# A recurrent layer with sorted expert feed-forward on eight cores: other places for the gathered rows, an interleaved weight load, sort work moved, a fourth buffer set

**Profiler page.** One profiled execution on the slowest core, in us unless ns is written; L12 is line 12 of the kernel. 1 busy time (PEld: TensorE's weight loads), 2 busy tenths in 40 slices (PEclk: granted clock), 3 DMA queues, 4 the chain that ended last, 5 costly groups with the idle time before them and its releaser, 6 DMA issues.

```text
span 1569.4 us, 28474 instructions; the slowest of 8 cores (1537.2 to 1569.4 us)
## 1 busy us (share of the span) xinstructions
PE 1371.8 (87%) x8148; PEld 742.8 (47%) x8148; DVE 530.8 (34%) x872; ACT 646.3 (41%) x1062; POOL 447.8 (29%) x386
## 2 busy tenths in 40 slices
PE   2878999987888499999999999999999989889950
PEld 2434445534565266666666666644444434334420
DVE  2376877788220000000000000001643535435554
ACT  4577797532553144444444444410322222212222
POOL 2001111325341001010110100023554646456664
PEclk9999999998898699999999999999999989999985
DMA  9633343453569927482929456496455354453332
GB/s 175 176 81 108 95 131 125 92 97 102 145 105 151 153 70 133 102 156 62 182 60 217 98 119 145 111 249 210 147 201 200 112 197 131 178 188 121 113 111 98
DMA packets 113401, 213.73 MB, mean 136 GB/s; under 512 B 6376, under 2 KB 80240, under 8 KB 111216
## 3 DMA queue, kind: packets, MB, share of 16 engines
q0 software_dynamic: 59904, 109.60, 33.9%
q1 hardware_dynamic: 53360, 102.31, 20.6%
HBM read 193.02 MB, written 67.11 MB: 166 GB/s over the span
## 4 chain that ended last, share of the span: by engine, by line
PE 49%; DMA 20%; POOL 11%; issue 8%; DVE 6%; ACT 4%; DVEq 2%; ACTq 1%; POOLq 0%; SPq 0%; another core or an unknown queue 0%
PE bank L689 35%; DMA xu<-x,idx_u 12%; PE bank L601 8%; POOL yu L469 4%; DMA w<-w 3%; POOL yu L460 3%; POOL out L473 2%; POOL xnu L459 2%; PE bank L727 2%; DMA inter<-st 2%; ACT junk L784 2%; DVE s_sb L958 2%; DMA x_a<-x 1%; PE bank L669 1%; DMA x_b<-x 1%
## 5 line engine op out<-in xcount | busy, mean ns | idle before, releaser
L689 PE MATMUL bank<-xT,w 128*128 128x374 bf16 x3584 | 581.1, 324 | 33.0 <-DMA w<-w 27.2
L689 PEld LDWEIGHTS bank<-xT,w 128*128 x3584 | 351.7, 98 | 250.7 <-issue 42.0
L765 ACT ACTIVATE st<-bank,b1sel 128x374 f32 x448 | 256.8, 573 | 347.8 <-PE bank L689 343.6
L1226 DVE TENSOR_TENSOR yv<-bank,xnb 128x512 f32<-128x512 f32 x64 | 41.2, 686 | 781.0 <-PE bank L727 609.6
L727 PE MATMUL bank<-wo_sb,itA 128*128 128x512 bf16 x1024 | 234.3, 389 | 27.0 <-DVEq L1228 25.1
L727 PE MATMUL bank<-wo_sb,itB 128*128 128x512 bf16 x1024 | 227.4, 381 | 3.4 <-DMA itB<-inter 3.4
L727 PEld LDWEIGHTS bank<-wo_sb,itA 128*128 128x128 bf16 x1024 | 101.8, 100 | 155.5 <-issue 40.9
L413 POOL DMA_DIRECT2D w<-w x64 | 47.7, 779 | 397.4 <-PE bank L689 375.9
L727 PEld LDWEIGHTS bank<-wo_sb,itB 128*128 128x128 bf16 x1024 | 100.6, 98 | 125.6 <-issue 6.2
L896 ACT ACT_TABLE_LOAD x32 | 41.1, 1283 | 262.5 <-DVEq L1236 262.5
L398 POOL TENSOR_SCALAR f_sb<-f_sb 128x512 f32<-128x512 f32 x64 | 51.0, 796 | 302.2 <-ACT f_sb L829 302.0
(11 more groups left out here) (171 smaller groups left out, 1127.2 us busy)
## 6 DMA issues: line engine op xcount, KB each, us to landing
w<-w POOLq DMA_DIRECT2D x64, 512.0 KB, 21.8
inter<-st SPq DMA_DIRECT2D x32, 1024.0 KB, 10.2
itA<-inter SPq DMA_DIRECT2D x8, 2048.0 KB, 9.7
itB<-inter SPq DMA_DIRECT2D x6, 2048.0 KB, 14.7
x_a<-x SPq DMA_DIRECT2D x4, 2048.0 KB, 13.2
xnr<-xn SPq DMA_DIRECT2D x8, 1024.0 KB, 7.3
x_b<-x SPq DMA_DIRECT2D x4, 2048.0 KB, 12.9
ysr<-ytm SPq DMA_DIRECT2D x16, 512.0 KB, 6.0
```

Of the source, the lines that this page charges most:

```text
L689: ins = te.matmul(bank[W1BANKS[n % NWB]][:, 0:SW], w1k[s % 2][k][:, bass.ds(v, 128)], xT[:, (j * KC + k) * XS:(j * KC + k) * XS + SW], sta ...
L765: ins = sc.activation(st[row(c)][:, bass.ds(v, SW)], bank[W1BANKS[n % NWB]][:, 0:SW], AF.Gelu, bias=b1sel[:, j * IC + c:j * IC + c + 1])
L1226: v.tensor_tensor(yv[b][:, half * TT:(half + 1) * TT], bank[2 * (n % 4) + half][:, :], xnb[b][:, half * TT:(half + 1) * TT], OP.add)
```

**Old kernel.**

- median of 3 runs: 1591.59 us (1578.42 to 1642.41)
- the profiled execution: its time; its span: 1571.01 us; 1569.4 us (core 7, cores 1537.2 to 1569.4)
- PE / DVE / ACT / POOL busy: 87% / 34% / 41% / 29%
- stretches by the timeline of core 7: recurrent chunks to about 395 us; FFN1 388 to 1030; FFN2 1030 to 1513; last rows stored at 1569
- PE waits over the span: weights of a slice 27.2 us; FFN2 for VectorE 25.1 us
- DMA share, 400 to 460 / 460 to 540 us: 0.46 to 0.57 / 0.91 to 1.10
- granted clock, 1120 to 1500 us: 0.96 of full speed

**Reference program.**

```python
xn = layernorm(x)
# recurrent part
xr = rmsnorm(xn);  f = max(sigmoid(xr @ wf.T), 0.9);  v = xr @ wiw.T;  o = sigmoid(xr @ wow.T)
h_t = f_t * h_{t-1} + (1 - f_t) * v_t          # a state per head; its sum over the head's v is used
s = xn + o * h.sum(-1)
# feed-forward part with one expert per token
e = argmax(xn @ W_router)
y = gelu(xn @ W1[e] + b1[e]) @ Wo + bo + xn
out = x + s * silu(layernorm(y))
```

**Change tried.** The gathered rows get 14 tiles: 6, used once each, in place of `w1k[1][0..2]`, and 8 in turn in the region of `yfm`, `OFF_LO`; the first eight of those wait for the transposes of `yfm`. The eight loads of slice 1 are issued among the gathers (`ROWS_AT`: after gather 9 comes row block 3, and so on). The second half of the sort (`digits`, `places`, `blocks` for `idx_u`) runs on VectorE after the last chunk, its matmuls stand behind slot 2 (`do_S3`), and ScalarE copies both halves of `xT` for slots 1 to 3. The biases are made on GpSimd between its clamps of chunks 55 to 58. FFN2 gets four sets of gathered rows, and both halves of `it[1]` are loaded for the first time behind the stores and the replicated vectors.

```diff
@@ -36,11 +36,14 @@
-XG = 12
+XG = 14
+XE = 6
+NU = 4
...
+ROWS_AT = {9: 3, 13: 4, 16: 5, 19: 0, 22: 1, 25: 2, 28: 6, 31: 7}
@@ -72,7 +75,8 @@
-SORT_AT = {49: 1, 52: 2, 53: 3, 54: 4, 55: 5, 56: 6, 59: 7, 60: 8, 61: 9}
+SORT_AT = {49: 1, 52: 2, 53: 3, 54: 4, 55: 5, 56: 6, 59: 7}
+BIAS_AT = {55: 0, 56: 1, 57: 2, 58: 3}
...
@@ -176,7 +182,8 @@
-    xg = [place("xg%d" % i, [128, D], BF16, OFF_W1 + 32 * KB + 2 * KB * i) for i in range(XG)]
+    xg = [place("xg%d" % i, [128, D], BF16, OFF_W1 + 32 * KB + 2 * KB * i if i < XE else OFF_LO + 2 * KB * (i - XE))
+          for i in range(XG)]
@@ -204,9 +211,10 @@
-    xu = [place("xu%d" % b, [128, D], F32, OFF_XT + 48 * KB + 8 * KB * b) for b in range(3)]
-    xnu = [place("xnu%d" % b, [128, D], BF16, OFF_XT + 52 * KB + 8 * KB * b) for b in range(3)]
-    yu = [place("yu%d" % b, [128, D], BF16, OFF_XT + 54 * KB + 8 * KB * b) for b in range(3)]
+    off_u = [OFF_XT + 48 * KB + 8 * KB * b for b in range(3)] + [OFF_C]
+    xu = [place("xu%d" % b, [128, D], F32, off_u[b]) for b in range(NU)]
+    xnu = [place("xnu%d" % b, [128, D], BF16, off_u[b] + 4 * KB) for b in range(NU)]
+    yu = [place("yu%d" % b, [128, D], BF16, off_u[b] + 6 * KB) for b in range(NU)]
...
@@ -272,6 +280,10 @@
+        def xb(b):
+
+            return (b, 1) if b < XE else (XE + (b - XE) % (XG - XE), (b - XE) // (XG - XE) + 1)
@@ -350,22 +362,16 @@
-                        free = g_of(SL - 1, CH - 1, 5)
-                        sy.wait_ge(w_R[free % NWB], nth(free, NWB))
-                        sy.dma_start(out=it[1][0][:, :], in_=inter[1, :, 0:16, :]).then_inc(d_it[1][0], 16)
-                        free = g_of(SL - 1, CH - 1, 7)
-                        sy.wait_ge(w_R[free % NWB], nth(free, NWB))
-                        sy.dma_start(out=it[1][1][:, 0:12 * TT], in_=inter[1, :, 16:28, :]).then_inc(d_it[1][1], 16)
                 for r in range(NR):
                     sy.wait_ge(d_st[r], stored(r, IC))
                 sy.dma_start(out=it[0][1][:, 12 * TT:16 * TT], in_=inter[0, :, 28:32, :]).then_inc(d_it[0][1], 16)
                 sy.wait_ge(w_R[(NG1 - 1) % NWB], nth(NG1 - 1, NWB))
                 for dst, src in ((bo_rep, bo), (gam_rep, gam), (bet_rep, bet)):
                     sy.dma_start(out=dst[:, :], in_=src[:].rearrange("(o d) -> o d", o=1).broadcast_to([128, D])).then_inc(d_rep, 16)
-                sy.dma_start(out=it[1][1][:, 12 * TT:16 * TT], in_=inter[1, :, 28:32, :]).then_inc(d_it[1][1], 16)
-                for t in range(2, NT):
+                for t in range(1, NT):
                     for h in range(2):
-                        sy.wait_ge(u_R, 4 * (t - 1))
+                        if t >= 2:
+                            sy.wait_ge(u_R, 4 * (t - 1))
                         sy.dma_start(out=it[t % 2][h][:, :], in_=inter[t, :, 16 * h:16 * h + 16, :]).then_inc(d_it[t % 2][h], 16)
@@ -401,13 +407,18 @@
-                    if b >= XG:
-                        last = TR["G", b - XG, 1]
-                        g.wait_ge(tr_R[last % 2], nth(last, 2))
+                    if XE <= b:
+                        i = (b - XE) // 2
+                        if b >= XG:
+                            ends = [TR["G", b - (XG - XE), 1]]
+                        else:
+                            ends = [TR["Y", NT - 2 + i // 2, 4 * (i % 2) + 2], TR["Y", NT - 2 + i // 2, 4 * (i % 2) + 3]]
+                        for last in ends:
+                            g.wait_ge(tr_R[last % 2], nth(last, 2))
                     g.indirect_dma_start(
-                        out=xg[b % XG][:, :], out_offset=None, in_=xnr[:, :],
+                        out=xg[xb(b)[0]][:, :], out_offset=None, in_=xnr[:, :],
                         in_offset=bass.IndirectOffsetOnAxis(ap=idx_s[:, b:b + 1], axis=0),
-                    ).then_inc(d_g[b % XG], 16)
+                    ).then_inc(d_g[xb(b)[0]], 16)
...
@@ -419,8 +430,31 @@
+                def bias(e):
...
+                    if e == 0:
+                        g.wait_ge(v_ge, 1)
+                    else:
+                        past = work[:, 224 + 32 * e:224 + 32 * e + NSLOT]
+                        g.tensor_tensor(d1, b1cm[:, e * IC:(e + 1) * IC], b1cm[:, (e - 1) * IC:e * IC], OP.subtract)
+                        g.drain()
+                        g.tensor_tensor(db, d1.rearrange("p (o c) -> p o c", o=1).broadcast_to([128, NSLOT, IC]),
+                                        past.rearrange("p (j o) -> p j o", o=1).broadcast_to([128, NSLOT, IC]), OP.mult)
+                        g.drain()
+                        g.tensor_tensor(b3, first_ if e == 1 else b3, db, OP.add)
+                        if e < E - 1:
+                            g.drain()
+                        else:
+                            g.drain().then_inc(g_b1, 1)
+
                 for n in range(NT * KC):
                     fmax(n)
+                    if n in BIAS_AT:
+                        bias(BIAS_AT[n])
@@ -431,13 +465,15 @@
-                load_rows(1, 6)
-                load_rows(1, 7)
-                for k in (3, 4, 5, 0, 1, 2):
-                    b = NBK - XG + (2 * k + XG - (NBK - XG) % XG) % XG + 1
-                    last = TR["G", b, 1]
-                    g.wait_ge(tr_R[last % 2], nth(last, 2))
-                    load_rows(1, k)
+                    if b in ROWS_AT:
+                        k = ROWS_AT[b]
+                        if k < 3:
+                            last = TR["G", 2 * k + 1, 1]
+                            g.wait_ge(tr_R[last % 2], nth(last, 2))
+                        elif k == 6:
+                            last = TR["S", 3]
+                            g.wait_ge(tr_R[last % 2], nth(last, 2))
+                        load_rows(1, k)
...
@@ -452,17 +488,17 @@
-                    b = n % 3
-                    if n >= 3:
-                        g.wait_ge(v_o, n - 2)
+                    b = n % NU
+                    if n >= NU:
+                        g.wait_ge(v_o, n - NU + 1)
                     off = bass.IndirectOffsetOnAxis(ap=idx_u[:, n:n + 1], axis=0)
...
@@ -480,14 +516,15 @@
                     g.wait_ge(d_st[r], stored(r, IC))
+                gather_unit(3)
                 unit(0)
                 unit(1)
                 for n in range(NB):
                     if n + 2 < NB:
                         unit(n + 2)
                     scatter(n)
-                    if n + 3 < NB:
-                        gather_unit(n + 3)
+                    if n + NU < NB:
+                        gather_unit(n + NU)
...
@@ -586,12 +623,20 @@
+                def do_S3():
+                    n = TR["S", 3]
+                    te.wait_ge(v_pos, 2)
+                    fill_tr(n)
+                    for b in range(NB):
+                        ins = te.matmul(bank[5 + n % 2][:, 0:2 * NB], oh_lo[:, b * 128:(b + 1) * 128],
+                                        r_unit[:, b * 2 * NB:(b + 1) * 2 * NB], start=(b == 0), stop=(b == NB - 1))
+                    ins.then_inc(tr_R[n % 2], 1)
@@ -696,7 +741,6 @@
                 for h in range(SB):
                     do_G(0, h)
-                do_S(3)
@@ -712,6 +756,8 @@
+                    if j == 2:
+                        do_S3()
@@ -877,10 +923,13 @@
-                sc.wait_ge(v_b1, 1)
+                sc.wait_ge(g_b1, 1)
+                sc.wait_ge(v_y, NT * KC)
                 for j in range(NSLOT):
                     for i in range(max(FC, SB)):
                         if i < SB and j + 1 < NSLOT:
+                            if j + 1 < 4:
+                                ev_G(j + 1, i, 0)
                             ev_G(j + 1, i, 1)
                         if i < FC:
                             gelu(sc, 0, i, j)
@@ -1051,7 +1100,7 @@
-                    v.drain()
+                    v.drain().then_inc(v_ge, 1)
...
@@ -1147,32 +1196,16 @@
                     v.drain().then_inc(v_idx, 1)
-                    digits(pos)
+
+                def sort8():
+
+                    digits(pos, sm[:, 32:64])
                     places()
-
-                def sort8():
                     blocks(r_unit, NB)
...
-                def sort9():
...
-                sort_part = {1: sort1, 2: sort2, 3: sort3, 4: sort4, 5: sort5, 6: sort6, 7: sort7, 8: sort8, 9: sort9}
+                sort_part = {1: sort1, 2: sort2, 3: sort3, 4: sort4, 5: sort5, 6: sort6, 7: sort7}
@@ -1199,10 +1232,12 @@
                 for n in range(NT * KC):
                     do_chunk(n)
-                v.wait_ge(vl_R, VL["S", 3] + 1)
-                ids(idx_u[:, :], NB)
-
-                for b in range(SB, NBK):
+                sort8()
+                n3 = TR["S", 3]
+                v.wait_ge(tr_R[n3 % 2], nth(n3, 2))
+                ids(idx_u[:, :], NB, bank[5 + n3 % 2], tr_F[n3 % 2], sm[:, 64:96])
+
+                for b in range(4 * SB, NBK):
                     n, j, h = TR["G", b, 0], b // SB, b % SB
```

(63 more changed lines are left out.)

**Effect.** Faster: a run takes 6.2% less time than it did.

| | before | after |
|---|---|---|
| median of 3 runs | 1591.59 us | 1489.0 us (1485.95 to 1534.86) |
| profiled execution: slowest core | 1569.4 us (core 7) | 1487.5 us (core 0) |
| cores' granted clock, mean | 0.949 to 0.961 | 0.971 to 0.981 |
| PE / DVE / ACT / POOL busy | 87 / 34 / 41 / 29% | 91 / 41 / 44 / 29% |

Ratio of the times 0.9385, interval 0.9212 to 0.9557; of each kernel the slowest of its three runs (1642.41 and 1534.86 us, the latter with a lower clock on one die) is left out of it. The kernel became faster.

A forecast was written before the change was run, and what follows sets the result against it. The prediction took the end to be set by when TensorE gets to its last unit and what follows; 12 + 18 + 63 = 93 us off 1580 gave about 1488 us, 8 times in 10 between 1460 and 1525.

The forecast's parts named there:

- 12 us at the end of the chunks: End of the chunks, VectorE the limit: second one-hot, biases, rest of the second sort and its matmuls leave the path, 12 us.
- 18 us at the weights of the second slice: Start of the second slice: loads issued among the gathers remove 18 of 27 us of waiting for its weights.
- 63 us in and behind the second matmul: FFN2 and its tail: four sets of gathered rows save 30 us of waits and slow starts, plus 33 behind it.
- the starting point, 1580 us: Whole kernel: time from which the 93 us were taken, between the profiled execution and the median.
- up to 40 called possible: Tail behind FFN2's last matmul: a back end that catches up gives up to 40 us; 33 were counted.
- this counter-effect: Slice 0: loads issued among the gathers delay gathers in the same queue, so only 18 of the 27 us count.
- its strongest case for the other side: Slice 1's loads starve slice 0 by some 30 us, FFN2 stays bound by GpSimd's issues: about 1620 us; slower: 0.02.

**Why the prediction was right, and which of its terms were not.**

The prediction gave 1488 us, in a range of 1460 to 1525, as three terms: 12 us at the end of the chunks, 18 us at the weights of the second slice, 63 us in and behind the second matmul. Measured were 1489.0 us. The direction and the main mechanism were right. That the sum met the time to 1 us is in part luck: the terms add up to 93 us, while the mean core gained 76 and the slowest cores of the two profiled executions lie 82 apart. Of the three terms one came out at 9, one near zero and one at 69; the starting point, 1580 us, was set 9 us above the profiled execution (1571.01), and that hid most of the difference.

1. **The main cause is the fourth set of gathered rows.** Put into the kernel before by itself it took the time to 0.9501 (0.9447 to 0.9555) of what it was, 1506.39 us, where the whole change took it to 0.9385 (0.9212 to 0.9557). Taken out of the changed kernel, it left 1574.28 us, 0.9909 (0.9863 to 0.9956) of before. With three sets the gather for a unit was issued only when the unit three before it was finished, and GpSimd's next addition was the one that needs those rows. With four, one more unit lies between a gather and its use. The pages' groups of that addition on the slowest cores, before and after (busy us, mean ns of one, idle time before it, and what ended it):

```profile
L468 POOL TENSOR_TENSOR xnb<-xnu,bo_rep 128x1024 f32<-128x1024 bf16 x32 | 69.0, 2156 | 197.1 <-DMA xu<-x,idx_u 190.3
```
```profile
L504 POOL TENSOR_TENSOR xnb<-xnu,bo_rep 128x1024 f32<-128x1024 bf16 x32 | 70.0, 2188 | 22.8 <-DMA xu<-x,idx_u 22.2
```

   GpSimd's waiting for gathered rows fell from 190.3 us to 22.2; as means of the eight cores it is 192 and 210 us in the two kernels with three sets and 8 to 29 in the five with four. TensorE's waits for VectorE, which gets these sums from GpSimd, fell from 25.1 us to 0.3.

2. **The second matmul and its tail were forecast at 63 us and gave 69**, as means of the eight cores: the matmul lasts 448.8 instead of 478.9 us (30, as forecast), and from its last matmul to the end of the kernel it is 19.6 instead of 58.5 us (39, where 33 was said and up to 40 called possible). The tail is the part that is easily missed. Busy shares don't show it. In either kernel the first finished rows are scattered some 75 us after the matmul begins (73.7 before, 75.6 after, means), so the work behind TensorE starts several units late. TensorE needs 13.8 us for a unit (two groups of 32 matmuls, 6.9 us apart). With three sets the loop on GpSimd took 15.7 us from scatter to scatter (fifth to twenty-fifth, mean of the cores) and did not catch up; with four it took 12.4 and did. So before, VectorE had three units' banks still to add when TensorE was done, on every core; on the slowest, where the last matmul ended at 1512.8:

```profile
1522.72 1.29 DVE L1226 TENSOR_TENSOR yv<-bank,xnb 128x512 f32<-128x512 f32 x2 [5.07 <-POOL xnb L468]
...
1536.66 1.29 DVE L1226 TENSOR_TENSOR yv<-bank,xnb 128x512 f32<-128x512 f32 x2 [5.61 <-POOL xnb L468]
...
1550.18 1.29 DVE L1226 TENSOR_TENSOR yv<-bank,xnb 128x512 f32<-128x512 f32 x2 [5.21 <-POOL xnb L468]
```

   With four sets one is left, the last, on every core:

```profile
1460.79 7.07 PE L773 MATMUL bank<-wo_sb,itB 128*128 128x512 bf16 x32
1468.04 1.29 DVE L1261 TENSOR_TENSOR yv<-bank,xnb 128x512 f32<-128x512 f32 x2 [5.72 <-PE bank L773]
```

3. **The end of the chunks was forecast at 12 us and gave 9.** From the first transposes of gathered rows to the end of the first slot's stretch the kernels with the sort and the biases as before took 25.0 to 26.5 us, and those with them moved 15.7 to 16.8. All of it was gained behind the first transpose, which came at 379.4 us before and 380.9 after. How much of it the sort and how much the biases gave was not separated.

4. **The step that failed is the 18 us for loads issued among the gathers.** The wait for the second slice did go, from 17.0 us to none (27.2 on the slowest core, which the prediction took for all). But the stretch from the first slot to the last gathered tile grew from 70.0 to 89.6 us, and it is the place of the loads that does it: with the loads put back behind the gathers the changed kernel took some 72 us for it. TensorE waited 12.6 us for gathered rows in the mean of the cores, 14.8 us in seven places on the slowest, and its matmuls were slow right after such waits (2.65 us for eight, where 1.43 is usual); the remainder was not split up. 17.0 gained and 19.6 lost make nothing. The prediction had named this counter-effect and priced it, with an earlier start of slice 0, at 9 us; its strongest case for the other side had it at 30. That the transfers were the limit there is read from their share alone: on the slowest core it was 0.92 to 1.03 from 400 to 460 us, where it had been 0.46 to 0.57 on the slowest core before.

5. That is no proof that the interleaving is useless in the changed kernel. With the eight loads put back behind the gathers, issued in one burst, the changed kernel took 1524.17 us: slice 0 was done 14 us earlier, but TensorE then waited 48.3 us. With one more wait, which held back the third slice's loads until the second's had landed, 26.7 us and 1504.56. So the loads of the third slice, issued some 45 us later in the same queue, had delayed those of the second. By the count of the loads' semaphore (means of the cores) seven of the eight had landed by 510.3 us without the hold and by 507.7 with it, but all eight by 543.1 and 521.1: the delay falls on the last of them. With the third slice's loads held, interleaving is still worth about 14 us at the start of the second matmul (1007.9 against 1022.3). With the hold, the burst is no outlier among the kernels that issue these loads one by one behind the gathers: the second slice begins at 521.5 us, where it begins at 514.5 in the kernel before and at 523.2 in that kernel with the fourth set. TensorE's wait there is longer (26.7 against 17.0 and 19.3 us) in part because it is done with slice 0 some 3 and 9 us earlier. The burst without the hold is later, at 543.6. When the third slice's loads were issued there, 4 or 5 of the second's eight had landed, against 6 or 7 in the two kernels that issue them one by one; this fits loads in flight sharing the rate, which no run tested by itself. On this the Trainium skill, in "DMA: Bandwidth & Descriptors", section "Two DMAs through the same engine are not ordered", says that descriptors within one queue of one engine start in order and that nothing orders transfers across the 16 engines. The run with the hold agrees in so far as the order of issue did not protect the earlier loads (48.3 against 26.7 us); whether the delay arises across engines, no run here shows.

6. What is left of the change beside the fourth set is worth about 17 us (1506.39 to 1489.0, though the intervals of the two ratios overlap): some 9 of it stand at the end of the chunks. The rest, with the later first loads of `it[1]` in it, was not separated; the starts of the second matmul in two kernels that are alike up to there (1015.1 and 1023.7) differ by as much.

**What to carry to other kernels.**

Where a step gathers for a unit only when an earlier unit has left the buffer, read the time of that loop for one unit off the timeline and compare it with the busy engine's. Here it was 15.7 against 13.8 us with three sets and 12.4 with four, and the fourth paid twice: 30 us in the matmul and 39 in the backlog behind it. Read the backlog as the distance from the last matmul to the end and compare it with one unit's own steps: here 58.5 against 19.6 us. A load that is moved ahead of a wait has to be charged to whatever shares its transfers: here 17 us of waiting for weights became 20 us of slower gathers.

**What the runs showed of the hardware.**

- **A VectorE operation with both inputs in SBUF took several times as long beside GpSimd's adds.** With four sets the two engines work at the same time. Groups of VectorE's in FFN2, before (core 7, 1090 to 1500 us) and after (core 0, 1080 to 1460 us; busy us, mean ns of one, idle before):

```profile
L1253 DVE TENSOR_TENSOR yu<-yu,gz 128x1024 bf16<-128x1024 bf16 x27 | 18.7, 691 | 7.6 <-issue 7.6
```
```profile
L1288 DVE TENSOR_TENSOR yu<-yu,gz 128x1024 bf16<-128x1024 bf16 x30 | 88.7, 2955 | 8.4 <-issue 8.4
```

  On the timeline after, it ends just after GpSimd's second add does:

```profile
1223.58 2.15 POOL L504 TENSOR_TENSOR xnb<-xnu,bo_rep 128x1024 f32<-128x1024 bf16 x1
1224.29 4.07 DVE L1288 TENSOR_TENSOR yu<-yu,gz 128x1024 bf16<-128x1024 bf16 x1 [0.61 <-issue]
1225.68 2.13 POOL L505 TENSOR_TENSOR yu<-yu,xnu 128x1024 bf16<-128x1024 bf16 x1
1228.44 1.22 DVE L1290 TENSOR_TENSOR zv<-xu,yu 128x1024 f32<-128x1024 f32 x1
```

  The operation starts 0.7 us into GpSimd's first add and takes 4.07 us, to 1228.36; GpSimd's second add ends at 1227.81, and these two adds are no longer than before (2.15 and 2.13 us, where the means were 2.16 and 2.15 before and are 2.19 and 2.22 after). In the same stretches the add `zv<-xu,yu` rose from 1225 to 1402 ns in the mean, and `yv<-bank,xnb`, which has one input in PSUM, stayed at 686. The Trainium skill, "SBUF — State Buffer", section "Who interferes with whom", says that a VectorE instruction with two inputs in SBUF contends with a GpSimd instruction that reads SBUF; the trace agrees, 0.69 against 2.96 us. It cost TensorE nothing here: its waits for VectorE in the second matmul are 0.3 us, and VectorE's busy time from 1080 to 1440 us, 288.47 of 360, stayed under TensorE's 357.92.
- **At the sort, either engine was the one delayed.** With the biases on GpSimd, the first one-hot took 4.75 to 4.92 us in the means over the cores, and 4.43 in each of the kernels that make the biases on VectorE. The engine that starts first kept its time. On four cores after, a bias add of 1.13 us had started 0.05 us before the one-hot, which took 5.35 to 5.37; on three, the one-hot started first and took 4.43, and GpSimd's operation beside it 4.88 to 5.05. On every core before, the one-hot started first, and GpSimd's clamp, 0.80 us in the mean of the run, took 4.30 to 4.32. Core 0 after, then core 0 before:

```profile
347.30 1.13 POOL L448 TENSOR_TENSOR b1sel<-b1sel,bias_step 128x448 f32<-128x448 f32 x1
347.35 5.36 DVE L1165 TENSOR_TENSOR oh_lo<-iota_bf,dig_bf 128x4096 bf16<-128x4096 bf16 x1
```
```profile
340.45 4.43 DVE L1116 TENSOR_TENSOR oh_lo<-iota_bf,dig_bf 128x4096 bf16<-128x4096 bf16 x1
341.04 4.31 POOL L398 TENSOR_SCALAR f_sb<-f_sb 128x512 f32<-128x512 f32 x1 [2.97 <-ACT f_sb L829]
```

- **The granted clock followed TensorE's waits.** From 1080 to 1440 us after, where TensorE hardly waits, it is 1.00; before, with the five waits, 0.96 from 1120 to 1500 us. With the second slice's loads issued behind the gathers in one burst, and TensorE without work, it stood at 0.50 to 0.51 from 500 to 540 us on core 0, the lower of the two levels, 1.2 GHz.
